# Weights of the next part in four shared regions, and a new order of work in the retention and the head attention

**Profiler page.** The page is one execution under the profiler, slowest core; times in us unless marked ns, Lnnn a source line. Parts: engine busy times, 40 slices in busy tenths (PEclk is TensorE's granted clock), DMA queues, the critical chain, the costliest instruction groups (busy, mean ns, idle before and its releaser), DMA issues. The chain is left out here.

```text
span 4072.7 us, 66069 instructions; the slowest of 8 cores (4048.0 to 4072.7 us)
## 1 busy us (share of the span) xinstructions
PE 3398.9 (83%) x24832; PEld 1751.0 (43%) x24832; DVE 1804.4 (44%) x2622; ACT 1286.4 (32%) x2633; POOL 254.8 (6%) x134
## 2 busy tenths in 40 slices
PE   5588888888768999999993777677776999999998
PEld 2265555555423444444441344343432444444443
DVE  1246666666532333333322555555542444444443
ACT  0065556555521221111212555555532001101100
POOL 0000000000010000000001000000000110111111
PEclk8799999999978999999996576776667999999999
DMA  9601010100077122222118011111008300111110
GB/s 226 180 24 42 32 43 32 42 32 32 22 149 143 58 60 83 83 83 83 43 36 170 32 48 38 43 43 43 33 22 164 90 26 37 63 63 63 62 42 32
DMA packets 113698, 269.23 MB, mean 66 GB/s; under 512 B 12710, under 2 KB 23974, under 8 KB 113388
## 3 DMA queue, kind: packets, MB, share of 16 engines
q1 hardware_dynamic: 74444, 202.03, 14.7%
q0 software_dynamic: 32608, 50.38, 8.0%
q10 hardware_dynamic: 6336, 12.58, 1.0%
HBM read 246.14 MB, written 69.21 MB: 77 GB/s over the span
## 5 line engine op out<-in xcount | busy, mean ns | idle before, releaser
L1396 PE MATMUL pb<-we_sb,h2T 128*128 128x512 bf16 x4096 | 905.9, 385 | 0.0
L1396 PEld LDWEIGHTS pb<-we_sb,h2T 128*128 128x128 bf16 x4096 | 405.4, 99 | 496.8 <-issue 26.9
L836 PE MATMUL pb<-xt,winp_sb 128*128 128x512 bf16 x2816 | 613.2, 381 | 3.8 <-DMA winp_sb<-winp 2.0
L1461 DVE SCALAR_TENSOR_TENSOR acc<-pb,gate,acc 128x512 f32<-128x512 f32 x512 | 384.4, 751 | 511.2 <-PE pb L1396 511.2
L836 PEld LDWEIGHTS pb<-xt,winp_sb 128*128 128x128 bf16 x2816 | 275.7, 98 | 339.2 <-issue 11.3
L820 PE MATMUL pb<-wout_sb,s_bf 128*128 128x512 bf16 x1408 | 317.1, 381 | 22.1 <-DMA wout_sb<-woutp 19.2
L879 ACT ACTIVATE su<-pb,v_cuv 128x512 bf16<-128x512 f32 x176 | 120.9, 687 | 653.3 <-PE pb L836 653.2
L918 DVE SCALAR_TENSOR_TENSOR s_bf<-pb,v_cuv,su 128x512 bf16<-128x512 f32 x176 | 132.2, 751 | 411.4 <-PE pb L836 390.2
L1039 PE MATMUL pb<-hnT,fWq_sb 128*128 128x256 bf16 x1024 | 194.5, 355 | 33.2 <-ACT Kc L1160 33.2
L820 PEld LDWEIGHTS pb<-wout_sb,s_bf 128*128 128x128 bf16 x1408 | 133.4, 98 | 187.4 <-issue 37.7
L411 PE MATMUL pb<-r_xnT,w_wk 128*128 128x256 bf16 x1024 | 148.0, 312 | 57.0 <-DVE r_hs L707 50.0
(11 more groups left out here) (189 smaller groups left out, 3982.4 us busy)
## 6 DMA issues: line engine op xcount, KB each, us to landing
r_xs<-x SPq DMA_DIRECT2D x32, 512.0 KB, 4.0
xb_s<-r_hs SPq DMA_DIRECT2D x32, 512.0 KB, 2.6
xb<-xb_s SPq DMA_DIRECT2D x32, 512.0 KB, 7.2
xr<-x SPq DMA_DIRECT2D x64, 256.0 KB, 3.8
xo<-xb_s SPq DMA_DIRECT2D x64, 256.0 KB, 4.3
x_s<-xo SPq DMA_DIRECT2D x64, 256.0 KB, 2.5
x1b<-x_s SPq DMA_DIRECT2D x32, 512.0 KB, 3.2
we_sb<-fWe POOLq DMA_DIRECT2D x8, 2048.0 KB, 63.4
```

The lines of the kernel that those rows point to most:

```text
L836: mm = e.matmul(pb[2 * (j % 2) + ug][:, 0:TT2], winv[:, kc, 256 * j + 128 * ug:256 * j + 128 * (ug + 1)], xt2v[:, kc, :], start=(kc == 0), ...
L1396: mm = e.matmul(pb[n % 6][:, 0:512], hv[:, kc, 128 * i:128 * (i + 1)], wev[x][:, kc, 512 * hf:512 * (hf + 1)], start=(kc == 0), stop=(kc = ...
L1461: do.go(e.scalar_tensor_tensor(out=a, in0=pb[n % 6][:, 0:512], scalar=gates[m % 2][:, 8 * i + x:8 * i + x + 1], in1=a, op0=ALU.mult, op1=A ...
```

**Timings so far.**

| | before |
|---|---|
| time, median of 3 (us) | 4096.64 (4092.13 to 4228.68) |
| profiled execution (us) | 4074.33, span 4072.7 on the slowest core |
| TensorE busy | 3398.9 us, 83% of the span |
| VectorE / ScalarE / GpSimd busy | 1804.4 / 1286.4 / 254.8 us |
| retention, 306 to 1020 us: TensorE busy, granted clock | 83 to 86 of each 102 us, 0.93 to 0.98 |
| feed-forward, 1326 to 2040 us | all but 0.3 of each 102 us, 1.00 |
| head attention, 2244 to 3060 us | 72 to 77 of each 102 us, 0.62 to 0.72 |
| experts, 3162 to 3978 us | 98.7 to 102 of each 102 us, 0.97 to 1.00 |

**Computes.**

```python
h = layernorm(x) * (1 + ca) + sa                       # modulation from silu(c) @ wmod
# part "r": multi-scale retention, 16 heads of 64
xn = ln(h); q, k, v = xn @ wq + bq, xn @ wk + bk, xn @ wv + bv
ret = einsum((q k^T / 8) * Dmat, v)                    # Dmat[n, m] = gamma^(n - m), causal
h = h + silu(xn @ wg + bg) * groupnorm(ret) @ wo + bo
# part "f": feed-forward of 2730 hidden units
u, g = split(ln(h) @ w_in + b_in); h = h + silu(u) * g @ w_out + b_out
x1 = x + ga * h
# part "h": attention among the 16 heads of one token
h = layernorm(x1) * (1 + cb) + sb
r = rmsnorm(h) * gamma1; q = r @ Wq + bq; k, v = split((r @ Wdown + bdown) @ Wup + bup)
h = h + softmax(q k^T / 8 over heads) v @ Wo + bo
# last part: eight dense experts
h2 = rmsnorm(h); gate = softmax(h2 @ Wg + bg)
out = x1 + gb * (h + sum_e gate_e * (h2 @ We[e]))
```

**Patch.** The weights wq, wk, wv and wg lie in four regions of one buffer that lives on. Once the last tile's projection with each of them has been done, GpSimd loads two strips of the feed-forward's input weights into its region, so that eight of the eleven strips are loaded while the retention ends. When the feed-forward's last input product is done, the head attention's weights are loaded into regions 0, 1 and 2, while the last output products run. Region 3 takes expert 0 and regions 0 to 2 later take experts 2 to 4; experts 0 and 1 are loaded after tokens of slot 16 and 20 of the head attention, not at its start.

In the retention, TensorE does all eight groups of the second projection, then the transposes of the next tile, and then the output projection. ScalarE does the normalisation of later rows after the first eight evictions, the evictions of the next tile after the last eight, and the gate's transposes at the end of the same slot. In the head attention, TensorE's values move to the next slot's start, the projection is halved around value transposes, the next tile's transposes and the output projection, and rows are normalised one slot earlier, with an eighth row buffer and a second value buffer.

```diff
+    wbig = sb("wbig", [128, 4 * NCH * D], BF16, big)
+    region = [wbig[:, NCH * D * i:NCH * D * (i + 1)] for i in range(4)]
-    wsb = {k: sb("w_" + k, [128, NCH * D], BF16, wst) for k in W_h}
+    wsb = {k: region[i] for i, k in enumerate(("wq", "wk", "wv", "wg"))}
...
     def p1_pe(e):
             if tile_ok(tau):
-                project_fm(tau, *(("wk", 8) if k == 0 else ("wg", 20)), range(4))
+                project_fm(tau, *(("wk", 8) if k == 0 else ("wg", 20)), range(NCH))
             if k == 1 and tile_ok(tau + 1):
                 norm_transposes(tau + 1)
             if sub_ok(s - 2):
                 output(s - 2)
-            if tile_ok(tau):
-                project_fm(tau, *(("wk", 8) if k == 0 else ("wg", 20)), range(4, NCH))
             if sub_ok(s - 1):
                 gate_transposes(s - 1)
...
+    def p1_pool(e):
+        for i in range(8):
+            e.wait_ge(S["pj"], 28 * (NT - 1) + (8, 16, 20, 28)[i // 2])
+            e.dma_start(out=wbig[:, 4096 * i:4096 * (i + 1)].rearrange("p (c n) -> p c n", n=512),
+                        in_=winp_h[:, 512 * i:512 * (i + 1)].rearrange("(c p) n -> p c n", p=128),
+                        ).then_inc(ahead["winp%d" % i], 16)
...
     def p2_pool(e):
-        for i in range(11):
+        for i in range(8, 11):
...
+        e.wait_ge(S["uv"], 2 * NPC * NT2)
+        for dst, src, n in ((fWq_sb, fWq_h, D), (fWd_sb, fWdown_h, HD), (fWo_sb, fWo_h, D)):
+            e.dma_start(out=dst.rearrange("p (c n) -> p c n", n=n),
+                        in_=src.rearrange("(c p) n -> p c n", p=128)).then_inc(ahead["w3"], 16)
+        e.dma_start(out=fWu_sb, in_=fWup_h).then_inc(ahead["w3"], 16)
...
     def p3_pe(e):
+            if s >= 1:
+                values(s - 1)
             if 0 <= s < NSUB:
                 scores(s)
+            if 0 <= tau < NT:
+                project(tau, k, 0)
             if 0 <= s < NSUB and k == 0:
                 value_transposes(s // 2)
+            if k == 1 and 0 <= tau + 1 < NT:
+                head_transposes(tau + 1)
             if s >= 1:
                 output(s - 1)
             if 0 <= tau < NT:
-                if k == 0:
-                    head_transposes(tau)
-                project(tau, k)
-            if 0 <= s < NSUB:
-                values(s)
+                project(tau, k, 1)
```

More of the change, by code:

```diff
@@ L170, in build @@
     bias_rows = lambda k, hf: brows[k][0][brows[k][1]:brows[k][1] + 64, 512 * hf:512 * (hf + 1)]
+    wbig = sb("wbig", [128, 4 * NCH * D], BF16, big)
+    region = [wbig[:, NCH * D * i:NCH * D * (i + 1)] for i in range(4)]
+    ahead = {k: nc.alloc_semaphore(name="ahead_" + k) for k in
+             ["w3"] + ["winp%d" % i for i in range(11)]}
     pb = [big.enter_context(nc.psum_tensor(f"pb{i}", [128, 512], F32)) for i in range(8)]
@@ L323, in build @@
     gst = sb("r_gst", [128, 6 * 16], F32, p1s)
-    wv_ = {k: wsb[k][:].rearrange("p (c n) -> p c n", n=D) for k in wsb}
+    wv_ = {k: wsb[k].rearrange("p (c n) -> p c n", n=D) for k in wsb}
     tv = lambda t: t[:].rearrange("p (c t) -> p c t", t=TT)
@@ L337, in build @@
             places += n
-        for hf in range(2):
-            if tile_ok(tau):
[L340 to L344, removed]
+        if tile_ok(tau):
+            ring_of += range(places, places + 8)
+            places += 8
+        if sub_ok(s - 2):
+            ring_wo += range(places, places + 2)
+            places += 2
     def p1_sync(e):
@@ L522, in p1_act @@
             p = tau % 2
+            if tile_ok(tau) and tau >= 2:
+                if k == 0:
+                    e.wait_ge(S["St"], 8 * (tau - 1))
+                    e.wait_ge(S["qt"], 2 * (tau - 1))
+                    e.wait_ge(S["kT"], 2 * (tau - 1))
+                else:
+                    e.wait_ge(S["GU"], 2 * tau - 1)
+            for j in range(NCH):
+                if tile_ok(tau) and k == 0:
+                    evict(tv(qf[p])[:, j, :], TT, AF.Identity, scale=np.float32(0.125),
+                          bias=fm("bq")[:, j:j + 1])
+                if tile_ok(tau) and k == 1 and j % 2 == 1:
+                    i = j // 2
+                    evict(vt[(2 * tau + i // 2) % 3][:, 512 * (i % 2):512 * (i % 2 + 1)], 512, AF.Copy)
+                n = s - 1
+                if sub_ok(n) and j == 3:
+                    if n:
+                        e.wait_ge(S["gn"], n)
+                    for hf in range(2):
+                        e.wait_ge(S["gs"], 2 * n + hf + 1)
+                        do.go(e.activation(out=sqb[:, 512 * hf:512 * (hf + 1)], in_=pb[6 + hf][:],
+                                           func=AF.Square), "gq")
+                if sub_ok(n) and j == 6:
+                    e.wait_ge(S["gv"], n + 1)
+                    do(e.activation(out=gst[:, 48:64], in_=gst[:, 48:64], func=AF.Ln,
+                                    bias=np.float32(EPS1)), "aa")
+                    do.go(e.activation(out=gst[:, 64:80], in_=gst[:, 48:64], func=AF.Exp,
+                                       scale=np.float32(-0.5)), "gr")
             n = s + 4
@@ L539, in p1_act @@
                                 scale=m[:, 1:2], bias=sm1[:]), "n2")
-            if tile_ok(tau) and tau >= 2:
-                if k == 0:
[L542 to L577, removed]
             n = s - 1
@@ L593, in p1_act @@
                         evict(tv(gf[p])[:, j, :], TT, AF.Silu, bias=fm("bg")[:, j:j + 1])
[L594 to L604, removed]
+            if k == 1 and tile_ok(tau + 1):
+                xv = tv(xnT[(tau + 1) % 2])
+                if tau >= 1:
+                    e.wait_ge(S["pj"], 28 * tau)
+                for b in range(2):
+                    e.wait_ge(S["xT"], 2 * (tau + 1) + b + 1)
+                    for c in range(4):
+                        do.go(e.activation(out=xv[:, 4 * b + c, :],
+                                           in_=pb[5 - b][:].bitcast(BF16)[:, 256 * c:256 * (c + 1)],
+                                           func=AF.Identity, scale=fm("w1")[:, 4 * b + c:4 * b + c + 1],
+                                           bias=fm("b1")[:, 4 * b + c:4 * b + c + 1]), "xTE")
+            n = s - 1
+            if sub_ok(n):
+                e.wait_ge(S["gT"], n + 1)
+                if n:
+                    e.wait_ge(S["wo"], 2 * n)
+                for c in range(NCH):
+                    do.go(e.activation(out=wf[:, 128 * c:128 * (c + 1)],
+                                       in_=pb[5][:].bitcast(BF16)[:, 128 * c:128 * (c + 1)],
+                                       func=AF.Identity, scale=fm("gnw")[:, c:c + 1],
+                                       bias=fm("gnb")[:, c:c + 1]), "gTE")
     def p1_dve(e):
@@ L730, in build @@
     p2s = contextlib.ExitStack()
+    fWq_sb, fWo_sb = region[0], region[1]
+    fWu_sb = wbig[0:HD, 2 * NCH * D:2 * NCH * D + 3 * D]
+    fWd_sb = wbig[:, 2 * NCH * D + 3 * D:2 * NCH * D + 3 * D + NCH * HD]
     TT2 = 512
     NT2 = T // TT2
-    winp_sb = sb("winp_sb", [128, NCH * 2 * NPD], BF16, p2s)
+    wtail = sb("wtail", [128, 3 * 4096], BF16, p2s)
     wout_sb = sb("wout_sb", [128, NPC * D], BF16, p2s)
@@ L746, in build @@
     rs2 = sb("rs2", [128, 4], F32, p2s)
-    winv = winp_sb[:].rearrange("p (c n) -> p c n", n=2 * NPD)
+    strips = [wbig[:, 4096 * i:4096 * (i + 1)] for i in range(8)]
+    strips += [wtail[:, 4096 * i:4096 * (i + 1)] for i in range(3)]
+    strips = [w.rearrange("p (c n) -> p c n", n=512) for w in strips]
     woutv = wout_sb[:].rearrange("p (c n) -> p c n", n=D)
@@ L787, in p2_pool @@
     def p2_pool(e):
-        for i in range(11):
-            e.dma_start(out=winv[:, :, 512 * i:512 * (i + 1)],
+        for i in range(8, 11):
+            e.dma_start(out=strips[i],
                         in_=winp_h[:, 512 * i:512 * (i + 1)].rearrange("(c p) n -> p c n", p=128),
-                        ).then_inc(S["winp%d" % i], 16)
+                        ).then_inc(ahead["winp%d" % i], 16)
         e.dma_start(out=woutv, in_=woutp_h.rearrange("(c p) n -> p c n", p=128)).then_inc(S["wout"], 16)
         e.wait_ge(S["wout"], 16)
+        e.wait_ge(S["uv"], 2 * NPC * NT2)
[3 more added lines that the diff above has]
+        e.dma_start(out=fWu_sb, in_=fWup_h).then_inc(ahead["w3"], 16)
     def p2_pe(e):
@@ L830, in p2_pe @@
                 if t == 0:
-                    e.wait_ge(S["winp%d" % (j // 2)], 16)
+                    e.wait_ge(ahead["winp%d" % (j // 2)], 16)
                 for ug in range(2):
@@ L836, in p2_pe @@
                         mm = e.matmul(pb[2 * (j % 2) + ug][:, 0:TT2],
-                                      winv[:, kc, 256 * j + 128 * ug:256 * j + 128 * (ug + 1)],
+                                      strips[j // 2][:, kc, 256 * (j % 2) + 128 * ug:256 * (j % 2) + 128 * (ug + 1)],
                                       xt2v[:, kc, :], start=(kc == 0), stop=(kc == NCH - 1))
@@ L948, in build @@
     wes = contextlib.ExitStack()
-    we_sb = [sb("we_sb%d" % x, [128, NCH * D], BF16, wes) for x in range(2)]
```

(159 more changed lines are left out.)

33 lines of the change are left out of this document (16 added, 17 removed).

**Outcome.** New time over old: 0.966, so faster.

The changed kernel took 3957.95 us (median of 4 runs) against 4094.39 us for the kernel before: the medians lie 136 us apart, and the ratio is 0.966, 95% interval 0.962 to 0.969. Each median includes one run in a slower state of the chip; the ratio is of the other runs. The forecast was 3860 us, 3770 to 3950 us.

The account below looks back on a forecast made before the run. The prediction took TensorE, busy 83% of the span, to bound the kernel. Its terms, 80 + 19 + 27 + 5 + 61 + 20 + 25 = 237 us of savings, gave 3860 us, between 3770 and 3950 us.

Parts of the forecast that it names:

- The failed step: Retention: waits for the additions and evictions shrink as output projection and ScalarE's normalisation move later; 80 us taken.
- TensorE's wait for VectorE's additions: Retention: of 69.4 us waiting for the addition that frees the bank pair after the output projection, most should go.
- the wait for the queries (qf): Retention: of 29.4 us that projections wait for ScalarE's evictions, half should go.
- the wait ahead of the gate's evictions (gf): Retention: 27.0 us that projections wait for ScalarE's evictions, said to mostly stay.
- VectorE's lateness: Retention: additions end behind the next slot's state update, 32 slots grow from 27 to 32 us; about 4205 us; slower 0.02.
- the clock a term only in the head attention: Head attention: granted clock of 0.62 to 0.72 may rise with fewer gaps; 25 us taken.
- Loads between parts: Between parts: earlier weight loads and sooner input rows save 19, 27 and 5 us; the loads' 51 us.
- The gap ahead of the head attention: Before the head attention: 54.7 us, with 17.7 us before the first transpose and sooner first input rows; 27 us taken.
- The feed-forward's wait for its output weights: Feed-forward: 19.2 us of waiting end, since eight of eleven strips are loaded by then.
- The 5 us ahead of the feed-forward: Gap before the feed-forward: same effect as ahead of the head attention; 5 us taken.
- Head attention: Head attention: 61 us from hnT, 20 us of smaller waits and 25 us from a higher clock; forecast 106 us.
- The wait for hnT: Head attention: 61.2 us vanish, because its transposes now stand ahead of the output projection.

**Why the prediction was wrong, and where it was right.**

**The failed step: the retention was to lose 80 us and grew by 20.5 (949.0 to 969.5 us).** A slot (128 tokens) makes two runs of projections, each group of products into one of two shared PSUM banks, which must be emptied before it is filled again. The forecast saw that putting the output projection behind all eight groups of the second projection removes TensorE's wait for VectorE's additions. It did: 69.4 us of it became none. It also took ScalarE's move of the normalisation behind the first eight evictions as a plain gain, for it halves the wait for the queries (qf). That wait did fall, from 29.4 to 11.9 us. But the forecast said that the wait ahead of the gate's evictions (gf) mostly stays, and it gave the one for the keys (kf) no term: they rose from 27.0 and 6.3 us to 54.5 and 44.5 us. What it left out is where the block went. Between the two runs of evictions TensorE can go on only as long as its two banks last, two groups or 1.92 us at full clock. Already before, ScalarE copied the state there and, in each tile's second slot, loaded a table, about 2.6 us in all, and TensorE waited 1.69 us behind it (kernel before, start us, duration us):

```profile
621.46 1.27 ACT L583 ACTIVATE r_Gbd<-r_G 64x512 bf16<-64x512 f32 x2
622.75 1.28 ACT L518 ACT_TABLE_LOAD   x1
...
624.66 1.91 PE L411 MATMUL pb<-r_xnT,w_wg 128*128 128x256 bf16 x16 [1.69 <-ACT r_gf L518]
```

With the normalisation in front of that, ScalarE emptied no bank for 4.0 to 5.3 us in every slot, and TensorE waited 3.35 us in a tile's first slot and 3.77 us in its second.

**The main cause, shown:** ScalarE's block between the two runs. With that block alone put back ahead of the first run, the kernel took 3886.51 us (ratio 0.951 against 0.966), and the retention 900.4 us, not 969.5. Of these 69 us TensorE's idle time gave 33.7 (159.5 to 125.8 us) and its busy time 35.3 (810.0 to 774.7 us, for the same products; means of the eight cores, with the products' ends as the trace models them). With the block's largest activation (1.24 us) handed to GpSimd, the kernel took 3872.28 us and the retention 885.4 us. VectorE's lateness, the forecast's way to a slower kernel (slots growing from 27 us; they took 28.54 us before), is not it: both runs left VectorE's list as it was, and the changed kernel's trace shows no wait of TensorE for the additions. Neither kernel lost the 80 us either: against 949.0 us before, the retention lost 48.6 and 63.6 us. With the block ahead of the first run, 57.7 us of waits for qf stand there from 300 to 1020 us; the rest of the gap to 80 us is open.

**The second part of the cost: the clock.** In the retention TensorE idled less than before (159.5 us against 175.9), but was busy longer for the same products (810.0 us against 773.1, some 4 us of it from a stretch at a granted clock of 0.81 at the start, told in the last section). The granted clock of the slots fell from 0.957 to 0.915. Before, one of the two slots of a tile had a wait near 4 us, and 32 products behind it took 6.11 us; behind a wait of 1.61 us as many took 3.65 us (kernel before):

```profile
603.46 6.11 PE L411 MATMUL pb<-r_xnT,w_wk 128*128 128x256 bf16 x32 [3.79 <-DVE r_hs L707]
...
633.27 3.65 PE L411 MATMUL pb<-r_xnT,w_wg 128*128 128x256 bf16 x32 [1.61 <-DVE r_hs L707]
```

After, both slots had such a wait (3.4 and 3.8 us), and part of the products behind each ran at a granted clock of 0.50, that is at 1.2 GHz (648.4 to 653.6 us behind a wait of 3.77 us). With twelve products that nobody reads put into that pause, the clock of the slots was 1.000, the retention took 916.7 us and the kernel 3897.83 us: the reduced clock cost the changed kernel about 50 us here, a part of which (0.957) the kernel before lost too. The Trainium skill says in "TensorE: Matmul & The Clock Gate", section "What's actually happening", that the reduced clock is the default and activity releases it. The trace agrees (0.915 with the pauses, 1.000 with the pauses filled). The forecast gave the clock a term only in the head attention, and only as a gain.

**Shared regions and loads beside the retention:** they cost it next to nothing. With the retention's order undone and the rest kept, it took 951.0 us, 949.0 before. That kernel took 3935.92 us, a ratio of 0.964 whose interval overlaps that of the changed kernel.

**Loads between parts: 51 us forecast, 38 found.** The gap ahead of the head attention shrank by 27.1 us, as forecast; what remains is the chain of input rows, statistics and normalisation (first rows ready at 2200.4 us, 28 us after the last product). But 7.8 us of it now stand inside the head attention, where the second product waits for the next normalised rows. (The loads beside the first rows, which the forecast put at 13 MB, were 8.9 MB by the sizes of the transfers.) The feed-forward's wait for its output weights (19.2 us) is gone, but 10.3 us came back: the head attention's weights now load during the last output products, and the residual rows, which TensorE's banks wait on, landed 9.8 us after their issue, not 4.4 us. That the weights delay them is what the times suggest; no run took the weights away. The feed-forward became 12.6 us shorter, not 19. The 5 us ahead of the feed-forward did not come (gap +1.5 us).

**Head attention: 106 us forecast, 101.9 found.** The wait for hnT fell by 58.8 us, and that for Qs stayed, both as forecast. TensorE idled 72.1 us less in it (241.3 to 169.3 us, with the 7.8 us above), where the forecast had 81, and was busy 29.9 us less (613.6 to 583.7 us), where it had 25 for a higher clock; the granted clock rose from 0.675 to 0.691. No run changed one without the other.

**Open:** set-up ended 2.5 to 4 us later in every trace of a changed kernel, for which no run was made. At the start of the retention, the changed kernel's own trace holds the stretch at 0.81, which by the two cores without it is about 4 of the 12.5 us that it lost there; with the normalisation put back ahead of the first run the start took 70.1 us, 69.5 before.

**What to carry to other kernels.**

Where one engine fills a few buffers and another empties them, count what the emptying engine does between two runs of evictions: each undivided block longer than the buffers last is a wait for the other, however idle both look on average. So when you move such a block, ask how long the producer can go on without a buffer at its new place; here it cost less at the slot's start, and least with its largest piece on another engine. And price a wait of TensorE of some microseconds by what follows it as well: here part of the products behind it ran at half the clock, and a tile with waits of 3.4 and 3.8 us took longer than one with a wait of 3.8 us and several of 1.7 us or less.

**What the runs showed that was not expected.**

Added work made the kernel faster: twelve products a slot that nobody reads, 2.75 us each time, took the retention from 969.5 to 916.7 us, since the granted clock of the slots then stayed at 1.000.

A third level of the granted clock, 0.81, appeared in the changed kernel's profiled execution alone among the six kernels profiled here, on cores 2 to 7 and only in about the first 300 us. The view by stretch shows it on core 2 (columns as above):

```profile
266.00:298.00 32.00, 28.73 (x226) 18.36 (x225) 18.25 (x30) 16.09 (x34) 0.00 (x0) 0.81 0.06 18
```

The six cores took 83.3 us from the first transpose to the first state update, and cores 0 and 1, without it, 77.9 us. The Trainium skill, "TensorE: Matmul & The Clock Gate", section "Seeing it yourself", describes a limit that takes a whole die to 13/16 of the full clock. The traces here show the value (0.81), but not the rest: cores 0 and 1 stayed without it while cores 2 and 3 of their die had it, and all eight cores ran the feed-forward from 1300 to 2040 us at 1.00.
